# Attention over eight key tiles: six of them weighed in three fp32r passes and two in fp32, in place of four and four

### What is the reference?

```python
def attn(x, w_q, b_q, w_k, b_k, w_v, b_v, w_out, b_out):      # x: 8 x 1024 x 128, fp32
    q, k, v = x @ w_q.T + b_q, x @ w_k.T + b_k, x @ w_v.T + b_v
    scores = jnp.einsum('bqd,bkd->bqk', q, k) / sqrt(128)
    out = jnp.einsum('bqk,bkd->bqd', jax.nn.softmax(scores, axis=-1), v)
    return out @ w_out.T + b_out

x = layernorm(x + attn(x, ...))
# then a mixture of 16 experts, the two best of each token, each of them
# (x @ W1 + b1) -> layernorm * g1 + be1 -> gelu -> @ W2 + b2, summed with the gates
x = layernorm(x + ffn(x, ...))
```

### What does the change do?

The split of the eight key tiles moves from 4 + 4 to 2 + 6: key tiles 2 and 3 leave the fp32 product and join the three fp32r passes. The tiles `x_hi`, `x_lo`, `pT[..][1]` and `pT_lo` grow from four key tiles to six, `pT[..][0]` shrinks to two. ScalarE's two copies of `turned` take 256 and 768 columns in place of 512 and 512, and VectorE's subtraction for `pT_lo` takes 768 in place of 512. `turn` waits for both earlier readers of `turned` ahead of its first transpose, since the wider one now reads both halves. The small operation that writes `minus_max` becomes a `tensor_scalar`.

```diff
-    KH = KT // 2
+    KF = KT // 4
+    KR = KT - KF
...
-            x_hi = [sb1(f"x_hi{i}", [P, KH, D], F32R) for i in range(2)]
-            x_lo = [sb1(f"x_lo{i}", [P, KH, D], F32R) for i in range(2)]
-            pT = [[sb1(f"pT{i}_{h}", [P, KH, CW], F32R if h else F32) for h in range(2)] for i in range(2)]
-            pT_lo = [sb1(f"pT_lo{i}", [P, KH, CW], F32R) for i in range(2)]
+            x_hi = [sb1(f"x_hi{i}", [P, KR, D], F32R) for i in range(2)]
+            x_lo = [sb1(f"x_lo{i}", [P, KR, D], F32R) for i in range(2)]
+            pT = [[sb1(f"pT{i}_{h}", [P, KR if h else KF, CW], F32R if h else F32) for h in range(2)] for i in range(2)]
+            pT_lo = [sb1(f"pT_lo{i}", [P, KR, CW], F32R) for i in range(2)]
...
+        def turned_keys(h):
+            return range(KF, KT) if h else range(0, KF)
+
+        def turned_half(h):
+            cols = turned[:].rearrange("p b c -> p (b c)")
+            return cols[:, turned_keys(h)[0] * P:(turned_keys(h)[-1] + 1) * P].rearrange("p (k q) -> p k q", q=P)
...
             def low_inputs(n):
                 pool.wait_ge(x_hi_ready, n + 1)
-                pool.tensor_tensor(x_lo[n % 2][:], x_tok[n][:, KH:KT, :], x_hi[n % 2][:].bitcast(F32),
+                pool.tensor_tensor(x_lo[n % 2][:], x_tok[n][:, KF:KT, :], x_hi[n % 2][:].bitcast(F32),
                                    ALU.subtract).then_inc(x_lo_ready, 1)
...
             def turn(s):
                 pe.wait_ge(probs_ready, s + 1)
+                wait(pe, pT_ready[0], s)
+                wait(pe, pT_ready[1], s)
                 for h in range(2):
-                    wait(pe, pT_ready[h], s)
                     for t in range(4):
...
                 for k in (2 * r, 2 * r + 1):
-                    h, i = k // KH, k % KH
+                    h, i = (1, k - KF) if k >= KF else (0, k)
...
-                act.copy(x_hi[n % 2][:], x_tok[n][:, KH:KT, :]).then_inc(x_hi_ready, 1)
+                act.copy(x_hi[n % 2][:], x_tok[n][:, KF:KT, :]).then_inc(x_hi_ready, 1)
...
-                    act.copy(pT[c][h][:, :, r * P:(r + 1) * P], turned[:, h, :].rearrange("p (k q) -> p k q", k=KH))\
+                    act.copy(pT[c][h][:, :, r * P:(r + 1) * P], turned_half(h))\
                         .then_inc(pT_hi_ready if h else pT_ready[0], 1)
...
                 dve.tensor_tensor(pT_lo[c][:, :, r * P:(r + 1) * P],
-                                  turned[:, 1, :].rearrange("p (k q) -> p k q", k=KH),
+                                  turned_half(1),
                                   pT[c][1][:, :, r * P:(r + 1) * P].bitcast(F32),
                                   ALU.subtract).then_inc(pT_ready[1], 1)
...
-                dve.scalar_tensor_tensor(out=minus_max[:, b:b + 1], in0=raw_max[:, b:b + 1],
-                                         scalar=shift_q[n % 2][:, j:j + 1], in1=shift_q[n % 2][:, j:j + 1],
-                                         op0=ALU.subtract, op1=ALU.add).then_inc(max_ready, 1)
+                dve.tensor_scalar(minus_max[:, b:b + 1], raw_max[:, b:b + 1], shift_q[n % 2][:, j:j + 1],
+                                  shift_q[n % 2][:, j:j + 1], ALU.subtract, ALU.add).then_inc(max_ready, 1)
```

### What does the profiler show before the change?

One profiled execution on the slowest core, in us unless ns is written; L12 is line 12 of the kernel. 1 busy time (PEld: TensorE's weight loads), 2 busy tenths in 40 slices (PEclk: granted clock), 3 DMA queues, 4 the chain that ended last, 5 costly groups with the idle time before them and its releaser, 6 DMA issues.

```text
span 612.2 us, 12462 instructions
## 1 busy us (share of the span) xinstructions
PE 509.0 (83%) x3015; PEld 393.9 (64%) x3016; DVE 450.9 (74%) x2249; ACT 361.1 (59%) x868; POOL 337.1 (55%) x370
## 2 busy tenths in 40 slices
PE   9699999999999999999983579989998089888620
PEld 6577787777877778777762267777776067676420
DVE  3778788889888898888988236767775277877870
ACT  3567887576666766667643027656765076777730
POOL 1010235656455664556656742777777336667775
PEclk9999999999999999999997768979999677988755
DMA  5800000110001100011011454554341144545310
GB/s 184 252 3 2 1 9 28 37 37 22 24 28 36 36 23 23 28 37 35 28 33 34 139 138 113 151 148 121 98 108 49 41 116 137 139 139 148 97 41 1
DMA packets 54678, 43.84 MB, mean 72 GB/s; under 512 B 10826, under 2 KB 48410, under 8 KB 54609
## 3 DMA queue, kind: packets, MB, share of 16 engines
q1 hardware_dynamic: 45392, 25.98, 15.9%
q0 software_dynamic: 9216, 17.07, 8.5%
HBM read 22.73 MB, written 22.35 MB: 74 GB/s over the span
## 4 chain that ended last, share of the span: by engine, by line
PE 53%; DVE 17%; SPq 9%; issue 8%; ACT 5%; POOL 4%; DMA 3%; ACTq 1%; POOLq 0%; DVEq 0%
PE value_sum L572 9%; PE turned L552 8%; PE scores L472 4%; PE scores L474 4%; PE scores L473 4%; SPq L349 3%; PE work L581 3%; PE scores L711 3%; POOL out_dram L459 2%; PE value_sum L711 2%; SPq L331 2%; DVE raw_max L980 2%; PE value_sum L472 2%; DMA partial_rows<-row_out,row_in 2%; PE value_sum L474 2%
## 5 line engine op out<-in xcount | busy, mean ns | idle before, releaser
L423 POOL DMA_INDIRECT routed_rows<-x,place x128 | 124.2, 970 | 62.2 <-issue 34.4
L459 POOL DMA_INDIRECT out_dram<-row_out,row_in x80 | 78.7, 983 | 47.7 <-issue 24.4
L459 POOL DMA_INDIRECT partial_rows<-row_out,row_in x80 | 78.7, 983 | 42.5 <-issue 21.7
L773 ACT ACTIVATE probs<-scores,minus_max 128x1024 f32<-128x1024 f32 x64 | 71.6, 1119 | 29.9 <-DVE minus_max L982 29.4
L980 DVE TENSOR_REDUCE raw_max<-scores 128x1 f32<-128x1024 f32 x64 | 78.0, 1219 | 12.0 <-PE scores L474 11.8
L872 ACT ACTIVATE normed<-scores,row_rstd 128x128 f32<-128x128 f32 x160 | 45.6, 368 | 62.1 <-DVE row_rstd L1281 60.6
L1292 DVE BATCH_NORM_STATS2 row_stats<-scores 128x6 f32<-128x128 f32 x160 | 44.7, 292 | 49.3 <-PE scores L711 49.2
L784 ACT COPY pT<-turned 128x512 f32<-128x512 f32 x64 | 37.4, 584 | 69.4 <-PE turned L552 69.0
L882 ACT ACTIVATE actT<-turned,g_cols 128x128 f32<-128x128 f32 x160 | 60.3, 464 | 19.1 <-PE turned L725 19.0
L552 PE MATMUL turned<-ident,probs 128*128 128x128 f32 x512 | 66.5, 273 | 3.7 <-ACT probs L773 3.6
L552 PEld LDWEIGHTS turned<-ident,probs 128*128 128x128 f32 x512 | 59.2, 141 | 13.5 <-ACT probs L773 6.4
(11 more groups left out here) (232 smaller groups left out, 1190.2 us busy)
## 6 DMA issues: line engine op xcount, KB each, us to landing
row_in<-routed_rows SPq DMA_DIRECT2D x160, 66.0 KB, 1.9
partial_in<-partial_rows SPq DMA_DIRECT2D x80, 64.0 KB
x_tok<-in_L_attn_x_dram SPq DMA_DIRECT2D x8, 512.0 KB, 4.2
routed_rows<-pad_row SPq DMA_DIRECT2D x32, 66.0 KB
routed_rows<-x,place POOLq DMA_INDIRECT x128, 2.3
partial_rows<-row_out,row_in POOLq DMA_INDIRECT x80
out_dram<-row_out,row_in POOLq DMA_INDIRECT x80
partial_rows<-pad_row SPq DMA_DIRECT2D x16, 64.0 KB
```

The costliest lines, as they stand in the source:

```text
L423: pool.indirect_dma_start(routed[s], bass.IndirectOffsetOnAxis(ap=place[rows_buffer(C)][:, t, s:s + 1], axis=0), x1[rows_buffer(C)][:, t, ...
L459: pool.indirect_dma_start(target, bass.IndirectOffsetOnAxis(ap=index, axis=0), row_out[g % OUT_BUFFERS][:, t, :], None, bounds_check=size ...
L773: act.activation(probs[s % 2][:], scores[s % 2][:].rearrange("p a b -> p (a b)"), ACT.Exp, bias=minus_max[:, s % 2:s % 2 + 1], accum_out=t ...
```

### How fast was the old version?

| | before |
|---|---|
| time, median of 3 runs | 612.55 us (611.25 to 613.53) |
| the profiled execution: its time, its span | 614.14 us, 612.2 us |
| busy share of the span: PE, PEld, DVE | 83%, 64%, 74% |
| busy share of the span: ACT, POOL | 59%, 55% |
| 170 to 210 us, in the attention stage: PE, DVE, ACT busy of 40 us | 39.14, 34.98, 26.53 us |
| the same stretch: granted TensorE clock | 1.00 |
| 310 to 330 us, end of the attention stage: PE, DVE busy of 20 us | 13.61, 17.33 us |

### What did the forecast say?

TensorE was taken to bound the attention stage, but not alone. Stops adding 5.7 us less about 1 us kept gave +4.7 us, taken as +4 since some stops absorb delay: 616.5 us, range 607.5 to 622.

### Faster or slower?

The edit cost 2.3% of the run time.

The changed kernel takes 626.23 us (median of 6 runs, 625.21 to 628.65), the kernel before 612.52 us beside it: 1.0230 times as long (95% interval 1.0207 to 1.0254), 13.7 us slower. It is slower, as forecast, but by over three times the forecast 4 us, and above the range.

The account below looks back on a forecast made before the run.

Parts of the forecast that it names:

- Two key tiles less in fp32 save TensorE some 5 us if it waits for nobody: Attention stage, 16 chunks: moving two key tiles from fp32 to fp32r passes saves 32 times 0.14 to 0.17 us.
- all but 1 us: TensorE's gain is lost in waits for VectorE, except about 1 us kept in the last batch with the last chunk.
- pT_lo costs 0.27 us more in each step: VectorE's subtraction grows from 512 to 768 columns at 1.04 ns each: 64 times 0.27 us, 17 us in all.
- Only three stops in each of seven projecting batches grow, 21 times 0.27, 5.7 us: TensorE's routing-step waits for VectorE's low part of the projection end 0.27 us later each, adding 5.7 us.
- The ten stops in four batches, 8.8 us: Waits before the change: TensorE stops in its routing step for VectorE's low part of the projection, 8.8 us in all.
- VectorE's idle eighth: VectorE is busy some seven eighths of the attention stage; the rival had it catch up in the rest.
- Little from the new form of minus_max: VectorE's small operation, 227 ns before the change, was expected to matter little; no separate size given.
- VectorE catches up and TensorE keeps 5 us, 607.5 us: Rival for the attention stage: stops don't grow, giving 607.5 us; chance of faster by over 0.5%: 0.24.

### Why the prediction had the direction right and the size wrong

The main cause of the measured outcome: the change takes work from TensorE just where TensorE then waits for VectorE, and gives VectorE 0.27 us more in each of 64 steps, a good part of which lie on the path. With the subtraction for pT_lo alone made narrow again (512 columns, 0.68 us, in place of 768, 0.95 us) the kernel took 618.1 us in place of 626.2: 8.1 of the 13.7 us. The next cause is GpSimd's subtraction x_lo, widened by the same constant, 2.8 us. With both narrow and minus_max written as before, the kernel took 613.4 us.

A batch has eight steps, 0 to 7, one for each query tile; all batches but the last also make projections for the next one.

- **"Two key tiles less in fp32 save TensorE some 5 us if it waits for nobody": not seen in the time, and forecast so for all but 1 us.** Two fp32 key tiles take 1.72 us in the chain, six fp32r passes at 0.23 us each about 1.39 us. With that saving alone undone the kernel took 627.8 us against 626.2, a difference that is not clear of noise. The trace shows 0.64 us of the saving kept in the last batch (31.22 us from its first row maximum to its last, 31.86 with the saving undone) and none in the batches before it; the rest fell into longer stops.
- **"pT_lo costs 0.27 us more in each step": right.** 684 to 950 ns.
- **"Only three stops in each of seven projecting batches grow, 21 times 0.27, 5.7 us": the step that failed.** Undoing the width gave 8.1 us in place of 5.7. The ten stops in four batches, 8.8 us, were read from the waits of TensorE's weight loads; its products stood still in three of them only, 2.6 us, as the other seven loads waited behind products that were still running. So the stops were no list of the steps in which VectorE's chain comes near the path. In a middle batch the narrow subtraction gave back 0.27 us in step 1, nothing in steps 2 and 5, where stops had been counted, 0.45 in step 3, 0.27 in step 4 and 0.26 in step 7, where none had; step 0 then grew by 0.27. That makes 1.0 us a batch where 0.8 was forecast: for these batches the price came out nearly right by luck. The rest came from the ends. The last batch, forecast at nothing since it projects nothing, gave 0.57 us, and batch 0, counted like the others, 2.4.
- **Behind the failed step: the prediction took it that VectorE would catch up after each stop.** In the trace after, the chain of waits leaves TensorE at 221.5 us and stays with VectorE, and ScalarE's exponential behind it, until 241.2 us but for 1.2 us; before, it was back on TensorE after 4.9 us. VectorE's idle eighth was hardly there to be used. Between 50 and 290 us it waited 10.2 us ahead of summed and 6.9 us ahead of base, each time for TensorE's answer to work that VectorE itself had just released; only its waits for the scores ahead of raw_max were slack, 7.4 us before, of which 2.7 us were left after. Against them stood 0.27 us in each of some fifty steps, about 13 us. So the delays of steps 1 to 4 added up until the transposes of the next step waited for the exponential, 3.0 us in five new stops in 240 us.
- **Not in the prediction: the granted clock in batch 0.** Between 30 and 34 us it fell from 1.00 to 0.52 and 0.63 in the changed kernel, and the score products took 0.43 us each in place of 0.23. TensorE had twice stood still for 2.0 us just before, waiting for VectorE's low part, in place of 1.6. With pT_lo narrow these waits were 1.8 us and the clock stayed at 1.00. It fell in all four kernels that had the wide subtraction and in none of the four that had the narrow one (one profiled execution of each), and cost some 1.6 us, an estimate from the durations at either level. So of the 8.1 us that the narrow subtraction gave back, about 6.5 are VectorE's added work itself, 24 times 0.27.
- **Not in the prediction at all: GpSimd's x_lo grows with the same constant.** It went from 1.30 to 1.84 us, and VectorE's rank_k, which runs beside it once in each of batches 2 to 6, cannot end before it; in batch 7 another small VectorE operation is held by it. The whole 0.55 us came onto the path: the time from one row maximum to the next with rank_k in it grew from 5.5 to 6.05 us in batches 2 to 6, with wide and with narrow pT_lo alike, and fell back to 5.50 with x_lo narrow. There the path runs from VectorE's variance (var) over GpSimd's operations, x_lo the last of them, back to VectorE. With x_lo alone made narrow the kernel took 623.4 us, 2.8 us less by the medians, 3.2 us in the trace's attention stage.
- **"Little from the new form of minus_max": right in size.** The operation grew from a median of 220 to 273 ns. Alone in the kernel before it cost 1.0 us (1.0016, 1.0003 to 1.0029); undone alone in the changed kernel it gave 0.3 us, which is not clear of noise, and 1.0 us in the trace's attention stage. My own expectation for the latter, 2 to 3.4 us, was wrong: I priced each of the 64 operations as on the path, and in about a quarter of the steps pT_lo started with the end of ScalarE's copy.
- **"VectorE catches up and TensorE keeps 5 us, 607.5 us": did not happen,** and not even with pT_lo, x_lo and minus_max all put back to their old cost: 613.4 us beside 612.7. In step 1 ScalarE's copy of 0.81 us, pT_lo and the low part of the projection take as long behind the transposes (2.20 us) as TensorE's path did before (2.15 us), and already before VectorE's low part ended only 0.16 us ahead of it. This part is read from the trace; no run shortened ScalarE's copy, its wider copy of x_hi (0.61 to 0.82 us), or changed the new order of waits ahead of the transposes.

The three undone together gave 12.8 us; alone they gave 8.1, 2.8 and 0.3, which makes 11.2. Each of these medians is uncertain by over 1 us, so the difference says nothing. From the first row maximum to the last the traces have 8.6, 3.2 and 1.0 us less alone, 12.8 in sum, and 13.1 together: there they add up.

### What carries over to other kernels?

When a change moves work from a busy engine to one that is some seven eighths busy, sort that engine's idle time first: waits for answers to its own work are no slack. Then price the addition in every step in which the second engine's chain comes near the path, and follow the chain of waits over a whole period, not the existing stops alone. Look through the diff for every operation that a changed constant widens, the ones on a lightly loaded engine too, and ask what runs beside each of them. A stop of TensorE that grows may cost more than its own length: read the granted clock in short windows behind it, as the mean of the stage does not show it. A saving that sits right ahead of a wait for another engine is worth only the difference to that engine's chain.

### What did the runs show of the hardware that I had not expected?

VectorE's rank_k, a tensor_tensor of 128 x 128 with both inputs in SBUF, takes 0.28 us; begun while GpSimd's subtraction x_lo was running, it ended just behind it. Before the change: x_lo and rank_k in the timeline,

```profile
219.45 1.29 POOL L417 TENSOR_TENSOR x_lo<-x_tok,x_hi 128x512 fp32r<-128x512 f32 x1
...
220.11 0.77 DVE L1062 TENSOR_TENSOR rank_k<-picked_h,rank 128x128 f32<-128x128 bf16 x1
```

and after it:

```profile
229.83 1.84 POOL L425 TENSOR_TENSOR x_lo<-x_tok,x_hi 128x768 fp32r<-128x768 f32 x1
...
230.76 1.05 DVE L1070 TENSOR_TENSOR rank_k<-picked_h,rank 128x128 f32<-128x128 bf16 x1
```

The ends of the two lie 0.14 us apart both times (220.74 and 220.88; 231.67 and 231.81), and 0.15 us in two more kernels, with x_lo of either width. That reads as one waiting for the other to finish, and not as a shared rate. The Trainium skill, "SBUF — State Buffer", section "Who interferes with whom", says so too: a VectorE instruction with two SBUF inputs contends with a GpSimd instruction that reads SBUF, the contention is an exclusive lock, and the order of issue decides who is blocked. The traces agree in all four kernels.

In batch 7 rank_k began ahead of x_lo and was out of its way. There a conversion of 128 x 4, 0.14 us in the median, was held in its place and ended 0.02 us after x_lo (which ended at 311.42):

```profile
309.73 1.71 DVE L1077 CAST x<-row_ids 128x4 uint32<-128x4 f32 x1
```

TensorE's granted clock fell to its lower level (0.52 in 30 to 32 us) behind two waits of 2.0 us and was back at 1.00 in 34 to 36 us; where the same waits were 1.8 or 1.6 us it stayed at 1.00.

On a single column, a tensor_scalar with two per-partition scalars took 273 ns where a scalar_tensor_tensor with one took a median of 220 ns: the operation that looks simpler was the slower one, in all 64 steps (272 to 276 ns).
